# A fused attention and mixture-of-experts block: head sums ahead of the expert loop, a straight run of expert tiles, and other orders at both ends

**Trace summary.** One profiled execution on the slowest core, in us unless ns is written; L12 is line 12 of the kernel. 1 busy time (PEld: TensorE's weight loads), 2 busy tenths in 40 slices (PEclk: granted clock), 3 DMA queues, 4 the chain that ended last, 5 costly groups with the idle time before them and its releaser, 6 DMA issues.

```text
span 136.8 us, 2550 instructions
## 1 busy us (share of the span) xinstructions
PE 125.7 (92%) x830; PEld 108.0 (79%) x830; DVE 79.2 (58%) x159; ACT 54.2 (40%) x106; POOL 34.3 (25%) x57
## 2 busy tenths in 40 slices
PE   4978879999999998999999999999999999999930
PEld 1244446788888885999889899999999989999920
DVE  0787895894338999993635538374040405952663
ACT  4263888449696836325262222313132221600000
POOL 7603043023876000020202010201020011197830
PEclk9999999999999999999999999999999999999996
DMA  3666999999932101038794977978899284103672
GB/s 95 221 223 119 342 334 213 189 397 400 378 133 77 54 5 29 14 62 296 239 350 155 297 261 184 386 222 316 230 292 349 86 256 141 46 6 109 167 233 103
DMA packets 20052, 27.40 MB, mean 200 GB/s; under 512 B 1336, under 2 KB 16864, under 8 KB 20040
## 3 DMA queue, kind: packets, MB, share of 16 engines
q1 hardware_dynamic: 16232, 22.48, 52.9%
q0 software_dynamic: 1408, 3.58, 8.4%
q10 hardware_dynamic: 2400, 1.19, 2.9%
HBM read 19.90 MB, written 7.34 MB: 199 GB/s over the span
## 4 chain that ended last, share of the span: by engine, by line
PE 46%; DMA 27%; DVE 9%; issue 7%; POOL 6%; SPq 1%; DVEq 1%; ACT 1%; POOLq 0%
DMA sorted_rows<-yrow 15%; PE ps L1052 13%; PE ps L1068 7%; POOL q_sb L438 6%; DMA sgu<-_ffn_shared_gate_up_dram 4%; PE ps L291 4%; PE ps L290 4%; PE ps L289 4%; DMA wqkv<-in_L_attn_w_qkv_dram 3%; PE ps L918 3%; PE ps L924 3%; PE ps L931 3%; DMA q_sb<-sorted_rows,slot_row 3%; DMA x_sb<-in_L_attn_x_dram 2%; DVE yrow L793 2%
## 5 line engine op out<-in xcount | busy, mean ns | idle before, releaser
L1052 PE MATMUL ps<-xgT,gu 128*128 128x144 f32 x256 | 34.1, 286 | 0.7 <-DVE sgu L772 0.7
L1052 PEld LDWEIGHTS ps<-xgT,gu 128*128 128x128 f32 x256 | 32.5, 190 | 1.4 <-ACT xgT L513 1.1
L429 POOL DMA_DIRECT2D sorted_rows<-yrow x8 | 5.6, 699 | 61.1 <-DVE yrow L793 61.1
L801 DVE TENSOR_TENSOR wqkv<-rz,ps 128x288 f32<-128x288 f32 x16 | 7.2, 452 | 23.4 <-ACT rz L552 23.4
L1068 PE MATMUL ps<-wqkv,dn 128*128 128x144 f32 x128 | 17.8, 291 | 0.1
L1068 PEld LDWEIGHTS ps<-wqkv,dn 128*128 128x128 f32 x128 | 16.2, 190 | 0.5 <-DVE wqkv L801 0.3
L552 ACT ACTIVATE rz<-ps 128x288 f32<-128x288 f32 x16 | 6.6, 410 | 23.5 <-PE ps L1052 23.5
L289 PE MATMUL ps<-xT_hi,sgu_hi 128*128 128x512 f32 x32 | 12.8, 399 | 0.0
L291 PE MATMUL ps<-xT_hi,sgu_lo 128*128 128x512 f32 x32 | 12.5, 390 | 0.0
L290 PE MATMUL ps<-xT_lo,sgu_hi 128*128 128x512 f32 x32 | 12.5, 389 | 0.0
L438 POOL DMA_INDIRECT q_sb<-sorted_rows,slot_row x8 | 9.9, 1243 | 4.9 <-POOLq L434 2.7
(11 more groups left out here) (157 smaller groups left out, 228.6 us busy)
## 6 DMA issues: line engine op xcount, KB each, us to landing
gu<-in_L_ffn_w_gate_up_dram SPq DMA_DIRECT2D x8, 1024.0 KB, 6.3
dn<-in_L_ffn_w_down_dram SPq DMA_DIRECT2D x8, 512.0 KB, 6.5
sorted_rows<-zeros SPq DMA_DIRECT2D x1, 2592.0 KB, 17.4
sorted_rows<-yrow POOLq DMA_DIRECT2D x10, 144.0 KB, 4.0
wqkv<-sorted_rows SPq DMA_DIRECT2D x10, 144.0 KB
x_sb<-in_L_attn_x_dram SPq DMA_DIRECT2D x4, 256.0 KB, 3.0
sgu<-_ffn_shared_gate_up_dram SPq DMA_DIRECT2D x1, 1024.0 KB, 6.1
rden_rows<-rden ACTq DMA_DIRECT2D x1, 1024.0 KB, 11.2
```

The source lines that it names most:

```text
L801: V.tensor_tensor(hr[:, 2 * h:2 * h + 2, :].rearrange("p f s -> p (f s)"), act_sb[:, h, 0:2 * SLOTS], ps[:, 2 * h + 1, 0:2 * SLOTS], ALU.m ...
L1052: ins = mm(ps[:, 2 * h + u, (f % 2) * SLOTS:(f % 2 + 1) * SLOTS], gu[p][:, kc, col:col + P], xgT[:, kc, :], start=(kc == 0), stop=(kc == K ...
```

**Timings so far.**

| | before |
|---|---|
| median of 3 runs | 138.51 us (138.23 to 139.15) |
| profiled execution, own time | 138.7 us |
| span of the profile | 136.8 us |
| TensorE busy | 125.7 us (92%) |
| VectorE, ScalarE, GpSimd busy | 79.2, 54.2, 34.3 us |
| granted TensorE clock, mean | 0.992 |

**Task.**

```python
xn = layernorm(x)                                   # x: (1, 1024, 256), no scale or bias
# linear attention, 16 heads of 16
q, k, v = split(xn @ w_qkv); q = elu(q) + 1; k = elu(k) + 1
decay = sigmoid(decay_param)                        # per head
kv_t = decay * kv_{t-1} + k_t * v_t;  ks_t = decay * ks_{t-1} + k_t
attn = (q * kv / max(sum_head(q * ks), 1e-6)) @ w_out
# 8 experts, top 1, gate on the expert's input; a shared expert
top, e = max(xn @ router_w.T);  xs = xn * sigmoid(top)
routed = (silu(xs @ wg_e[:, :512]) * (xs @ wg_e[:, 512:])) @ wd_e
shared = (silu(xn @ sg[:, :512]) * (xn @ sg[:, 512:])) @ sd
out = x + attn + routed + shared
```

**Change tried.**

- In front: wv is loaded ahead of x's second half; VectorE normalises three of each four blocks, ScalarE one; the token transposes go by column half, each half with its own signal; logits(0) stands before the second transposes, and the logits' waits are split between xT_hi and xT_lo; ScalarE copies sgu_hi and VectorE makes sgu_lo later, among the qkv tiles; the decay product stands behind ranks().
- Shared tile 0 comes after all qkv tiles. The scans of k and their products with q come earlier, the head sums stand in front of the expert loop, in banks 6 and 3, and what hangs on them comes earlier among the expert tiles.
- ScalarE's and VectorE's loops over expert tiles become seven written-out tiles and one loop for the rest.
- rspread's loads move from SyncE's queue to ScalarE's. The last transpose back is done inside shared tile (7, 0).
- The final adds of y run four blocks ahead of the adds of the accumulators.

```diff
@@ -282,6 +280,7 @@
 gate_bank = [4, 0, 2, 4, 0, 2, 4, 2]
+den_bank = [6, 3]
 bank_user = {3: 0, 4: 1, 5: 2, 6: 3}
@@ -304,9 +303,9 @@
     sp.wait_ge(s_x[1], 16)
+    w_load(2, s_wv)
     x_load(2)
     x_load(3)
-    w_load(2, s_wv)
     w_load(0, s_wq)
@@ -352,13 +351,8 @@
         refill(e)
-    rows_of(6)
-
-    sp.wait_ge(s_rdram, 16)
-    for c in range(KC):
-        sp.dma_start(rspread[:, c, :].rearrange("p (i t) -> p i t", i=NT),
-                     rden_rows.rearrange("(i c p) t -> c p i t", c=KC, p=P)[c]).then_inc(s_spread, 16)
-    rows_of(7)
+    for e in range(E - 2, E):
+        rows_of(e)
     sp.wait_ge(s_xg, 16 * ends[7] + 16)
@@ -406,11 +400,6 @@
-    for h in range(2):
-        pool.wait_ge(s_shi, h + 1)
-        cols = slice(h * F, (h + 1) * F)
-        pool.tensor_tensor(sgu_lo[:, 1, cols], sgu[:, 1, cols], sgu_hi[:, 1, cols].bitcast(F32), ALU.subtract).then_inc(s_slo, 1)
-
@@ -446,12 +435,12 @@
         act.wait_ge(s_rstd, n + 1)
-        for i in (n * TH + 2, n * TH + 3):
+        for i in range(n * TH + 3, (n + 1) * TH):
             A(xn[:, i, :], x_sb[:, i, :], ACT.Identity, scale=rstd[:, i:i + 1], bias=shift[:, i:i + 1]).then_inc(s_xna, 1)
     def x_hi(n):
-        act.wait_ge(s_xT, TH * (n + 1))
         for c in range(KC):
+            act.wait_ge(s_xT, n * KC + c + 1)
             A(xT_hi[:, c, n * 512:(n + 1) * 512], ps[:, 4 + c, :], ACT.Copy).then_inc(s_xhi, 1)
@@ -467,23 +456,20 @@
     x_hi(0)
+    act.wait_ge(s_wv, 16)
+    A(wqkv_hi[:, :, 2 * D:3 * D], wqkv[:, :, 2 * D:3 * D], ACT.Copy).then_inc(s_whv, 1)
     act.wait_ge(s_wq, 16)
     A(wqkv_hi[:, :, 0:D], wqkv[:, :, 0:D], ACT.Copy).then_inc(s_whq, 1)
-    act.wait_ge(s_wv, 16)
-    A(wqkv_hi[:, :, 2 * D:3 * D], wqkv[:, :, 2 * D:3 * D], ACT.Copy).then_inc(s_whv, 1)
     act.wait_ge(s_var, 2)
...
     x_hi(1)
-    act.wait_ge(s_sgu, 16)
-    for h in range(2):
-        A(sgu_hi[:, 1, h * F:(h + 1) * F], sgu[:, 1, h * F:(h + 1) * F], ACT.Copy).then_inc(s_shi, 1)
...
-        act.wait_ge(s_xT, NT)
+        act.wait_ge(s_xT, NH * KC)
         act.wait_ge(s_slot, 1)
@@ -502,6 +488,10 @@
                 A(lrow[:, 1, :], ps[0:2 * E, ROUTE, :], ACT.Copy).then_inc(s_lcopy, 1)
+            if t in (2, 5):
+                c = t // 3
+                act.wait_ge(s_sgu, 16)
+                A(sgu_hi[:, c, :], sgu[:, c, :], ACT.Copy).then_inc(s_shi, 1)
             if t == 5:
@@ -530,8 +520,8 @@
         gate_silu(k)
...
+        if k == 0:
+            total = act.value_load(plan[0:1, E - 1:E], min_val=E, max_val=TILES)
         if k == FC - 1:
@@ -542,48 +532,48 @@
             hidden_hi(k - 1)
...
+        if k in (3, 4):
+            qk_high(k - 3)
+
...
         act.wait_ge(s_den, n + 1)
-        A(den_h[:, n * 512:(n + 1) * 512], ps[0:HEADS, 7, :], ACT.Copy).then_inc(s_denc, 1)
-
...
     den_copy(0)
-    qk_high(1)
-    expert_tiles(two, three_)
     den_copy(1)
+    hidden_hi(LAST - 1)
     act.wait_ge(s_denc, NH)
     act.dma_start(den_rows.rearrange("(i h) t -> h i t", h=HEADS), den_h.rearrange("h (i t) -> h i t", t=P)).then_inc(s_denst, 16)
-    expert_tiles(three_, four)
+    expert_tile(0)
     act.wait_ge(s_denst, 16)
     act.dma_start(den[:, :], den_rows).then_inc(s_denld, 16)
-    expert_tiles(four, six)
+    expert_tile(1)
     act.wait_ge(s_rden, 1)
     act.dma_start(rden_rows.rearrange("(q d) t -> q d t", d=HD), rden[:, :].unsqueeze(1).broadcast_to([NT * HEADS, HD, P])).then_inc(s_rdram, 16)
-    expert_tiles(six, total)
-    gate_silu(LAST)
-    hidden_hi(LAST)
+    expert_tile(2)
+    expert_tile(3)
+    act.wait_ge(s_rdram, 16)
+    for c in range(KC):
+        act.dma_start(rspread[:, c, :].rearrange("p (i t) -> p i t", i=NT),
+                      rden_rows.rearrange("(i c p) t -> c p i t", c=KC, p=P)[c]).then_inc(s_spread, 16)
+    expert_tile(4)
+    expert_tile(5)
     for c in range(KC):
...
         A(att_hi[:, c, :], kvsum[:, c, :], ACT.Copy).then_inc(s_atth, 1)
+    expert_tile(6)
+    with act.Fori(E - 1, total) as t:
+        expert_tile(t)
+    gate_silu(LAST)
+    hidden_hi(LAST)
@@ -626,7 +616,7 @@
         V.scalar_tensor_tensor(shift[:, h], mv[:, h, 0], -1.0, rstd[:, h], ALU.mult, ALU.mult).then_inc(s_rstd, 1)
-        for i in (n * TH, n * TH + 1):
+        for i in range(n * TH, n * TH + 3):
             V.tensor_scalar(xn[:, i, :], x_sb[:, i, :], mv[:, i, 0:1], rstd[:, i:i + 1], ALU.subtract, ALU.mult).then_inc(s_xn, 1)
@@ -701,36 +691,15 @@
     V.reciprocal(dec_h[:, :], dec_1[:, :]).then_inc(s_dech, 1)
-    dve.wait_ge(s_sgu, 16)
-    V.tensor_copy(sgu_hi[:, 0, :], sgu[:, 0, :]).then_inc(s_sgh, 1)
-    dve.wait_ge(s_sgh, 1)
-    V.tensor_tensor(sgu_lo[:, 0, :], sgu[:, 0, :], sgu_hi[:, 0, :].bitcast(F32), ALU.subtract).then_inc(s_sgl, 1)
-    x_lo(1)
     dve.wait_ge(s_wlk, 1)
...
     V.tensor_copy(lrow[:, 0, :], ps[0:2 * E, ROUTE, :]).then_inc(s_lcopy, 1)
+    x_lo(1)
...
-
-    for a in range(2 * NH):
...
-        if a == 0:
-            dve.wait_ge(s_decp, 1)
-            V.tensor_copy(decay[:, :], ps[:, 7, 64:64 + KC]).then_inc(s_decay, 1)
...
@@ -741,6 +710,29 @@
+    for a in range(2 * NH):
+        c, cols = half(a)
...
+        if a == 2 * NH - 1:
+            k_scan(0)
+        dve.wait_ge(s_er, 2 * a + 2)
+        V.scalar_tensor_tensor(q_sb[:, c, cols], ps[:, (3 * a + 2) % 4, :], 1.0, ez[:, 1, :], ALU.add, ALU.max).then_inc(s_q, 1)
+        if a == 0:
+            choose()
+        if a == 1:
+            place()
+        if a == KC:
+            for h in range(KC):
+                dve.wait_ge(s_shi, h + 1)
+                V.tensor_tensor(sgu_lo[:, h, :], sgu[:, h, :], sgu_hi[:, h, :].bitcast(F32), ALU.subtract).then_inc(s_slo, 1)
+            dve.wait_ge(s_decp, 1)
+            V.tensor_copy(decay[:, :], ps[:, 7, 256:256 + KC]).then_inc(s_decay, 1)
+    k_scan(1)
+
@@ -771,17 +764,19 @@
-    dve.wait_ge(s_sgl, 1)
+    dve.wait_ge(s_slo, KC)
     dve.wait_ge(s_plan, 1)
...
         hidden(k)
-        if k < 6:
-            read_end((0, 1, 2, 3, 4, 7)[k])
-        if k < 2 * NH:
-            k_scan(k)
-        elif k < 2 * NH + 2:
-            q_ksum(2 * (k - 2 * NH))
-            q_ksum(2 * (k - 2 * NH) + 1)
+        if k < 2:
+            k_scan(k + 2)
+        elif k < 4:
+            q_ksum(2 * (k - 2))
+            q_ksum(2 * (k - 2) + 1)
+        elif k < 6:
+            qk_low(k - 4)
+        else:
+            total = dve.value_load(plan[0:1, E - 1:E], min_val=E, max_val=TILES)
         if k >= 1:
@@ -792,61 +787,55 @@
...
+    expert_tile(0)
     kv_scan(0)
     kv_scan(1)
-    expert_tiles(one_, two)
-    qk_low(0)
+    expert_tile(1)
+    dve.wait_ge(s_denld, 16)
+    link(V.tensor_scalar(den[:, :], den[:, :], EPS_DEN, None, ALU.max))
+    V.reciprocal(rden[:, :], den[:, :]).then_inc(s_rden, 1)
     kv_scan(2)
-    expert_tiles(two, three_)
-    qk_low(1)
+    expert_tile(2)
     kv_scan(3)
-    expert_tiles(three_, four)
+    dve.wait_ge(s_phi, 2)
+    V.tensor_tensor(sdn_lo, sdn[:, :, :], sdn_hi.bitcast(F32), ALU.subtract).then_inc(s_plo, 1)
+    expert_tile(3)
     for c in range(KC):
...
         V.tensor_tensor(kvsum[:, c, :], q_sb[:, c, :], kvsum[:, c, :], ALU.mult).then_inc(s_qkv_sum, 1)
-    expert_tiles(four, five)
-    dve.wait_ge(s_denld, 16)
-    link(V.tensor_scalar(den[:, :], den[:, :], EPS_DEN, None, ALU.max))
-    V.reciprocal(rden[:, :], den[:, :]).then_inc(s_rden, 1)
-    dve.wait_ge(s_phi, 2)
-    V.tensor_tensor(sdn_lo, sdn[:, :, :], sdn_hi.bitcast(F32), ALU.subtract).then_inc(s_plo, 1)
-    expert_tiles(five, total)
-    rows_copy(total)
-    hidden(LAST)
     V.tensor_tensor(wout_lo, wout[:, :, :], wout_hi.bitcast(F32), ALU.subtract).then_inc(s_plo, 1)
+    expert_tile(4)
+    expert_tile(5)
     dve.wait_ge(s_spread, 16 * KC)
...
         V.tensor_tensor(kvsum[:, c, :], kvsum[:, c, :], rspread[:, c, :], ALU.mult).then_inc(s_att, 1)
-    hidden_lo(LAST)
+    expert_tile(6)
     for c in range(KC):
...
-
-    for i in range(NT):
...
+    with dve.Fori(E - 1, total) as t:
+        expert_tile(t)
+    rows_copy(total)
+    hidden(LAST)
+    hidden_lo(LAST)
+
+    for i in range(NT + TH):
+        if i < NT:
+            dve.wait_ge(s_gather[i], 16)
+            V.tensor_tensor(x_sb[:, i, :], x_sb[:, i, :], y_tok[:, i, :], ALU.add).then_inc(s_sum, 1)
+        if i >= TH:
+            dve.wait_ge(s_acc, i - TH + 1)
+            dve.wait_ge(s_sum, i - TH + 1)
+            V.tensor_tensor(x_sb[:, i - TH, :], x_sb[:, i - TH, :], ps[:, i - TH, 0:D], ALU.add).then_inc(s_fin, 1)
@@ -854,34 +843,35 @@
     def transpose_tokens(n):
-        for j in range(TH):
-            i = n * TH + j
-            if j < 2:
-                pe.wait_ge(s_xn, 2 * n + j + 1)
-            else:
-                pe.wait_ge(s_xna, 2 * n + j - 1)
-            if n and j == 0:
-                pe.wait_ge(s_xlo, 2)
-            for c in range(KC):
-                ins = tr(ps[:, 4 + c, j * P:(j + 1) * P], xn[:, i, c * P:(c + 1) * P], ident[:, :])
+        if n:
```

(139 more changed lines are left out.)

9 lines of the change are left out of this document (removed).

**After the run.** Change in run time: -3.8%.

The kernel takes 133.66 us (median, 132.51 to 133.70), against 138.56 us for the kernel before (138.23 to 139.15): ratio 0.9622, 95% interval 0.9561 to 0.9683. It is faster by 4.9 us. The profiled execution took 133.63 us with a span of 132.0 us. Some executions of a kernel are a few per cent slower than its others; a ratio is taken over the others alone, and none is given where too few are left.

The account below looks back on a forecast made before the run. TensorE was taken to bound the kernel from about 8 to 131 us; 138.5 - 1.5 (TensorE) - 1.3 (tail) = 135.7 us. Predicted 135.6 us, range 133.4 to 137.6; faster by over 1% 0.80, within 1% 0.13, slower 0.07.

Parts of the forecast that it names:

- What bounds the kernel: TensorE: From about 8 to 131 us TensorE is busy; a gain must shorten its few front gaps or the tail.
- The front brings qkv_tile(4) 2.5 us sooner: Front: with waits at logits, transposes and wv cut, qkv_tile(4) starts some 2.5 us sooner; decay matmuls (0.53 us) return later.
- 0.5 us of new waiting around the head sums: Behind the front: fuller VectorE and ScalarE; head sums need qk_low(1) before the first expert, costing 0.5 us.
- the prediction's strongest way to the other side: Middle: rden's 1 MB broadcast collides with gu and dn refills and stores; ScalarE waits, TensorE stalls 4 us: 140 us.
- TensorE's net is 1.5 us: Whole TensorE path: the front's gain, less returning decay matmuls and new head-sum waiting, nets 1.5 us.
- The tail gives 1.3 us: Tail: last gather lands near 130.7 us, not 133.7; fin adds 3 to 7 follow sum(7), ending 133.4 against 134.66 us.
- both slow last stores: Tail: y stores of 6.84 and 4.79 us shrink to about 4 and 2.5 with the broadcast moved; gathers start 3 us sooner.

**Why the prediction had the right side and too small a size.**

The main cause of the 4.9 us is the front: the kernel before, with only the new front (loads, normalisation, transposes, logits, sgu's split, decay product, place of shared tile 0), took 134.81 us against 139.08 us, a ratio of 0.9691, where the whole change has 0.9622. TensorE is the path from 9 us on, and whatever it does not wait there shifts the expert tiles, the stores of y, the gathers and the end: in that kernel TensorE's last matmul and the first gather both came sooner, by 3.69 and 3.87 us.

The prediction had 2.9 us of gain; the ratio of 0.9622 makes 133.3 us of the 138.5 it started from, at the lower end of its range of 133.4 to 137.6 us.

- *What bounds the kernel: TensorE, so only its gaps and the tail count.* Right. Its busy time stayed the same (125.7 and 125.1 us), and both the front's gaps and the tail moved the time.
- *The front brings qkv_tile(4) 2.5 us sooner, and 2 us of it, after the decay product, stay.* Too small, and the first step that failed: by the fourth expert tile 4.42 us had been gained. qkv_tile(4) started 3.44 us sooner (18.55 instead of 21.99 us). I added up only some of the waits, and only in front of this tile. The load of wv ahead of x's second half does more than take away TensorE's wait for wv: VectorE no longer stands 0.93 us for wv's high part, and its subtraction takes 0.68 instead of 1.35 us, with which the second rstd (the scale of the second half's normalisation) is ready 1.6 us sooner. In the kernel before:

```profile
11.65 1.35 DVE L640 TENSOR_TENSOR wqkv_lo<-wqkv,wqkv_hi 128x512 fp32r<-128x512 f32 x1 [0.93 <-ACT wqkv_hi L473]
```

  In the changed kernel:

```profile
10.68 0.68 DVE L630 TENSOR_TENSOR wqkv_lo<-wqkv,wqkv_hi 128x512 fp32r<-128x512 f32 x1
```

  With wv loaded late again in the new front, 1.68 us of the start of qkv_tile(4) were lost behind the first qkv tile in the one trace. Behind qkv_tile(4) the decay product came back (0.53 us), but two waits went on which the prediction had nothing: 0.65 us ahead of the first expert tile, and the second tile's down product, which took 2.56 instead of 2.17 us.
- *0.5 us of new waiting around the head sums.* Wrong place and size. The head sums cost no wait. From the fourth to the eighth expert tile 2.91 us were lost, to slow DMA transfers: stores of y took 5.5 to 7.1 us, and VectorE's copies into the one buffer `yrow`, and with them the down product, stood behind them. In the kernel with only the final adds in the old order 3.10 us were lost there, and TensorE's waits ended with loads of rows and weights instead. With rden's chain (the 1 MB broadcast of the head sums' reciprocals to DRAM, its loads and the products with it) put back late, the tiles ran 6.6 us apart without a wait. This is the prediction's strongest way to the other side, the broadcast colliding with the refills and the stores in the middle, at 2.9 instead of 4 us; but ScalarE's wait for the broadcast was not what held TensorE.
- *TensorE's net is 1.5 us.* The last matmul came 1.64 us sooner. The number agrees by luck, because the two errors above cancel: 4.42 us gained, against the 2 us that I had, and 2.91 us lost, against 0.5.
- *The tail gives 1.3 us, since five accumulator adds stand behind the last y, which lands at 130.7 us.* This is the other step that failed, and with the net of TensorE right it is the term by which the sum missed: the tail gave 3.16 us (6.03 down to 2.87). The mechanism exists: with rden's chain late, five adds stand behind the last y, and take 1.74 us (I had 5 x 0.45). But in the changed kernel the last y was added at 126.76 us; my 130.7, less the 1.5 us that TensorE was to bring, is 129.2, so I was 2.4 us late, and the five adds did not stand behind it. I had the last stores about right: the gathers were to start 3 + 1.5 us sooner and started 4.29 us sooner (115.01 instead of 119.30), and the last copy into `yrow` waits for the transpose and no longer for DMA. What I left at its old length was the first gather's issue, 3.10 us, which took 1.04: before, it ran while VectorE made att_lo (119.13 to 121.48 us), and now VectorE was done. The two lines of the kernel before:

```profile
119.13 2.35 DVE L842 TENSOR_TENSOR att_lo<-kvsum,att_hi 128x1024 fp32r<-128x1024 f32 x2
119.30 3.10 POOL L438 DMA_INDIRECT q_sb<-sorted_rows,slot_row  x1 [2.75 <-POOLq L434]
```

  The prediction also put both slow last stores beside the broadcast: it had landed by 108.5 us (97.3 + 11.2), and the second of them, from 109.64 us, ran beside its loads. The gathers' last issue ended at 124.87 instead of 131.37 us, 6.5 us sooner, and TensorE became the end.
- *Adding y ahead.* Neither cost nor gain could be measured: with the old order alone the kernel took 134.24 us, ratio 0.9626.

Front and tail are not a sum of two independent gains. With the front alone the gain is 4.3 us, with all of the change 4.9 us, and the intervals of the two ratios overlap. With rden's chain late the ratio is 0.9629, the same as with it early (0.9622): its early place costs 2.6 us of TensorE's time in the middle and takes 3.4 us from the tail.

Not settled is what the rest of the change is worth without the front (its runs took 136.02 and 138.5 to 138.7 us). Nor is it settled whether it is the bytes of rden's broadcast or its loads that slow the transfers in the middle, as neither was tried by itself. Neither can be the whole of it, for the fourth slow store (5.86 us, issued at 93.94 us) ran after both: ScalarE's queue, which carries them, moved no packet from 90 to 100 us. What the traces offer, untested, is the order against the load of the next expert's weights `gu` (1 MB). With rden's chain late, four stores issued about 1.2 us ahead of that load took 3.2 to 4.1 us. In the changed kernel the second to fourth slow stores, late because VectorE's copy was late, were issued 0.2 to 1.3 us behind it and took 5.5 to 6.2 us.

**What to carry to other kernels.**

Where one engine is busy end to end, price a change of its front by when its next tiles can start, followed through every engine that feeds them, and not by the sum of the waits that the profile shows: earlier inputs shorten chains that were hidden under those waits. Ahead of a copy that the busy engine needs, put no work that waits for a load: with sgu's split there, TensorE stood 3.6 us and the whole gain of the front was gone (139.09 us). And a bulk transfer that is moved away from the end lands among the stores and loads in the middle: price there what waits for them, such as the copy into a buffer of which there is one, and the loads of the next rows and weights.

**What the runs showed of the hardware.**

- A gather issued by GpSimd took 1.04 us with VectorE idle, and 3.10, 3.11 and 2.51 us where VectorE was in a two-input fp32 subtraction; each of these three ended 0.9 us after VectorE's instruction did (122.40 against 121.48 us before; 117.23 against 116.31 us with rden's chain late). The Trainium skill, "SBUF — State Buffer", section "SBUF: two separate sides", says that VectorE and GpSimd share one port pair under an exclusive lock, which a VectorE operation with two SBUF inputs takes only against a GpSimd operation that reads SBUF. The gather may be such an operation, as its row numbers (`slot_row`) lie in SBUF, and the traces agree for this order of start; that it is this lock, they cannot show. By the same section whichever starts first keeps the pair for its whole instruction. For the other order the traces do not bear that out: a two-input add that began at 117.79 us, inside a gather's issue (117.66 us, 0.95 us long), took 0.43 us.
- Where GpSimd and VectorE both subtracted fp32 tiles, VectorE's took 2.33 us instead of 1.23, and GpSimd's pair 3.49 instead of 2.53 us.
- After 3.61 us without a matmul TensorE's granted clock was 0.50 (the 1.2 GHz level) from 22 to 24 us, and a pair of matmuls that took 0.71 us took 1.19. A gap of 0.71 us in the kernel before left it at 1.00. The Trainium skill, "TensorE: Matmul & The Clock Gate", section "What's actually happening", has the throttled state as the default that activity releases; this trace agrees, with 1.00 again from 25 us.
- Four stores of 144 KB of y took 5.5 to 7.1 us in the changed kernel, the first two beside rden's 1 MB broadcast and all four beside loads of weights, and 3.2 to 4.1 us at the same places without rden's traffic. Loads of weights were enough at times: a store of the kernel before, issued at 60.16 us beside loads of weights and rows alone, took 5.9 us. The broadcast took 14.0 us among the middle tiles and 11.2 us near the end.
